# First layer: partial maxima written into the tile that is transposed, keys joined from their bank, row sums and squares on ScalarE

## The diff under test

Three things change in the first layer.

1. The maxima of two of the five score blocks went to a small tile of their own (mp), from which a reduction and a copy moved them into the tile that is transposed (mx). They are now written straight into mx, using its columns behind the first 32 for the partial ones, and one reduction joins the three partial maxima. The order of two parts inside the score banks is exchanged to match, and the copy is gone.
2. The keys' two halves were made separately (ScalarE the high one, VectorE the low one) and joined in two operations. Now VectorE first multiplies the high half with (row hi - row lo) and adds the positions, and then reads the bank itself: bank * row lo + that. The subtraction is gone, and the join stands ahead at the evacuation of the keys' bank.
3. Mean and variance of the rows loaded ahead (batches 1 to 3) were made by VectorE. Now ScalarE makes a pass over each 128 rows that sums them (14 steps before their batch), one small pass for the means, and a pass each that sums the squares of their distances from the mean (12 steps before). VectorE copies the means and makes variance plus epsilon from the sums.

```diff
-        kk = [sc.sb("k_hi", [P, S], F16), sc.sb("k_lo", [P, S], F16)]
+        kk = [sc.sb("k_hi", [P, S], F16), sc.sb("k_placed", [P, S], F16)]
...
-        STATS = {"n1": (-13, -12, -11, -10), "n2": (33, 33, 34, 34), "n3": (43, 43, 44, 44)}
+
+        FSUM, FSQ = -14, -12
+        STATS = {"n2": (33, 33, 34, 34), "n3": (43, 43, 44, 44)}
...
-                PARTS = (((0, 3, 0),), ((1, 3, 0),), ((0, 2, 0), (0, 0, 3 * P)), ((1, 2, 0), (1, 0, 3 * P)),
+                PARTS = (((0, 3, 0),), ((1, 3, 0),), ((0, 0, 0), (0, 2, P)), ((1, 0, 0), (1, 2, P)),
                          ((0, 1, 0), (1, 1, 2 * P)))
...
+                def sum_front(b, t):
+                    act.wait_ge(s_xf, 16 * b)
+                    if b > 1 or t > 0:
+                        act.wait_ge(*(s_fs, TT * (b - 1) + t) if t else (s_fq, TT * (b - 1)))
+                    act.activation(squares[:, :], xf[:, t, :], ACT.Identity, scale=1.0, bias=0.0,
+                                   accum_out=fsum[:, t:t + 1]).then_inc(s_fs, 1)
+
+                def square_front(b, t):
+
+                    if t == 0:
+                        act.wait_ge(s_fs, TT * b)
+                        act.activation(fmean[:, :], fsum[:, :], ACT.Copy, scale=1.0 / D).then_inc(s_fm, 1)
+                        act.wait_ge(s_fm, b)
+                    else:
+                        act.wait_ge(s_fq, TT * (b - 1) + t)
+                    act.activation(squares[:, :], xf[:, t, :], ACT.Square, scale=-1.0, bias=fmean[:, t:t + 1],
+                                   accum_out=fsq[:, t:t + 1]).then_inc(s_fq, 1)
...
-                    act.wait_ge(s_kb, 2 * b + i + 1)
+                    act.wait_ge(*((s_kd, b + 1), (s_kb, b + 1))[i])
...
+                        for k, work in ((FSUM, sum_front), (FSQ, square_front)):
+                            if i != 2 and at(n, k) is not None and at(n, k) > 0:
+                                work(at(n, k), i if i < 2 else i - 1)
...
+                    if u[0] == "n1":
+                        dve.wait_ge(s_fq, TT * u[1])
+                        dve.tensor_copy(mv[:, :, 0], fmean[:, :])
+                        dve.tensor_scalar(ve[:, :], fsq[:, :], 1.0 / D, EPS, ALU.mult, ALU.add).then_inc(s_ve, 1)
+                        return
...
-                def stack_keys(u):
+                def join_keys(u):
+
                     b = u[1]
-                    dve.wait_ge(s_kh, b + 1)
-                    dve.tensor_tensor(kk[1][:, :], bank_of(u)[:, :], kk[0][:, :], ALU.subtract).then_inc(s_kd, 1)
-
-                def join_keys(b):
                     if b >= 1:
                         dve.wait_ge(s_kr, 4 * b)
+                    dve.wait_ge(s_kh, b + 1)
+                    dve.scalar_tensor_tensor(kk[1][:, :], kk[0][:, :], row["place"][:, 0:1], posr[:, :],
+                                             ALU.mult, ALU.add).then_inc(s_kt, 1)
+                    dve.wait_ge(s_kt, b + 1)
+                    dve.scalar_tensor_tensor(kb[:, 0, :], bank_of(u)[:, :], row["lo"][:, 0:1], kk[1][:, :],
+                                             ALU.mult, ALU.add).then_inc(s_kd, 1)
+
+                def add_key_maxima(b):
                     dve.wait_ge(s_kd, b + 1)
-                    tiny(dve.scalar_tensor_tensor(kb[:, 1, :], kk[0][:, :], row["hi"][:, 0:1], posr[:, :],
-                                                  ALU.mult, ALU.add))
-                    dve.scalar_tensor_tensor(kb[:, 0, :], kk[1][:, :], row["lo"][:, 0:1], kb[:, 1, :],
-                                             ALU.mult, ALU.add).then_inc(s_kb, 1)
-
-                def add_key_maxima(b):
-                    dve.wait_ge(s_kb, 2 * b + 1)
                     dve.tensor_scalar(kb[:, 1, :], kb[:, 0, :], row["max"][:, 0:1], None, ALU.add).then_inc(s_kb, 1)
...
-                            ins = dve.tensor_reduce(mp[:, g % 2, GP * (i - 2) + pp, :],
+                            ins = dve.tensor_reduce(mx[:, g % 2, :].rearrange("p (o e a t) -> p e a t o", o=4, e=2, t=TT)[:, i - 2, pp, 0, :],
...
-                    m3 = mx[:, g % 2, 0:32].rearrange("p (h t) -> p h t", t=TT)
-                    ch.tick(dve.tensor_reduce(m3[:, :, 2], mp[:, g % 2, :, 0:3], AX.X, ALU.max))
-                    ch.settle()
-                    dve.tensor_copy(m3[:, :, 0], mp[:, g % 2, :, 3]).then_inc(s_mx, 1)
+                    m4 = mx[:, g % 2, :].rearrange("p (o h t) -> p h t o", o=4, t=TT)
+                    dve.tensor_reduce(m4[:, :, 2, 0], m4[:, :, 0, 1:4], AX.X, ALU.max).then_inc(s_mx, 1)
...
-                        if kind == "n1":
-                            dve.wait_ge(s_xf, 16 * b)
-                            statistics(t, xf)
-                        else:
-                            dve.wait_ge(s_ad, TT * add_no["a" + str(int(kind[1]) - 1), b] + t + 1)
-                            statistics(t, xb)
+                        dve.wait_ge(s_ad, TT * add_no["a" + str(int(kind[1]) - 1), b] + t + 1)
+                        statistics(t, xb)
...
-                    if at(n, FRONT["K"]) is not None:
-                        join_keys(at(n, FRONT["K"]))
...
+        ch.tick(dve.tensor_tensor(row["place"][:, :], row["hi"][:, :], row["lo"][:, :], ALU.subtract))
```

More of the change, by code:

```diff
@@ L255, in layer0 @@
         mx = sc.sb("mx", [P, 2, P])
-        mp = sc.sb("mp", [P, 2, 8, TT])
         mh = [sc.sb("m_hi", [32, 2, P], F16), sc.sb("m_lo", [32, 2, P], F16)]
@@ L275, in layer0 @@
         xl, yl = xf, on
+        squares = sc.sb("squares", [P, D])
+        fsum = sc.sb("front_sum", [P, TT])
+        fmean = sc.sb("front_mean", [P, TT])
+        fsq = sc.sb("front_squares", [P, TT])
         banks = [sc.ps(f"bank{i}", [P, S]) for i in range(8)]
@@ L285, in layer0 @@
         s_ve = sc.sem("s_variance")
+        s_fs = sc.sem("s_front_summed")
+        s_fm = sc.sem("s_front_mean")
+        s_fq = sc.sem("s_front_squared")
         s_pw = sc.sem("s_rstd")
@@ L300, in layer0 @@
         s_kd = sc.sem("s_keys_out")
+        s_kt = sc.sem("s_keys_hi_placed")
         s_kb = sc.sem("s_keys_both")
@@ L1042, in evacuate @@
                     elif kind == "K":
-                        stack_keys(u)
+                        join_keys(u)
                     elif kind == "V":
@@ L1243, in __init__ @@
         self.STORED = 16 * KT * G1 * UP // S
-        self.row = {n: keep.sb(f"row_{n}", [P, 1]) for n in ("hi", "lo", "pos", "max", "even", "odd")}
+        self.row = {n: keep.sb(f"row_{n}", [P, 1]) for n in ("hi", "lo", "pos", "max", "even", "odd", "place")}
     def prepare(self, sc):
```

## What the kernel has to compute

```python
def _layernorm(x, axis=-1, eps=1e-05):
    m = jnp.mean(x, axis=axis, keepdims=True)
    v = jnp.var(x, axis=axis, keepdims=True)
    return (x - m) / jnp.sqrt(v + eps)
...
# attention of the first layer: 32 heads of 16, one key and value head for all
q = (hidden_states @ Wq).reshape(b, s, NUM_HEADS, HEAD_DIM)
kv = hidden_states @ Wkv
k, v = (kv[..., :HEAD_DIM], kv[..., HEAD_DIM:])
scores = jnp.einsum('bqhd,bkd->bhqk', q, k) * scale
bias = slopes[:, None, None] * (pos[None, None, :] - pos[None, :, None])
scores = jnp.where(causal[None, None], scores + bias[None], -jnp.inf)
attn = jax.nn.softmax(scores, axis=-1)
out = jnp.einsum('bhqk,bkd->bqhd', attn, v).reshape(b, s, h)
return out @ Wo
...
x = x + _layernorm(_L0_attn_ref(_layernorm(x), Wq, Wkv, Wo))
x = x + _layernorm(_L0_ffn_ref(_layernorm(x), q_scales, q_vals, bias))
# then an attention and a ternary octonion feed-forward of a second layer, likewise
```

## Baseline

| | us |
|---|---|
| median of 3 executions (lowest, highest) | 2206.61 (2206.54, 2209.78) |
| the profiled execution | 2208.5 |
| its span in the profile | 2206.4 |
| TensorE matmuls busy, whole span | 2057.1 |
| VectorE busy, whole span | 1765.1 |
| ScalarE busy, whole span | 1389.4 |
| GpSimd busy, whole span | 936.4 |
| TensorE's matmuls waiting for the maxima that go to mp, 100 to 600 us | 13.6 |
| VectorE's query operation (q_lo from a bank, 128x512), mean of one | 0.750 |
| an exponential on ScalarE (128x512 from a bank), mean of one | 0.687 |

### One profiled run, no edit

One profiled execution on the slowest core, in us unless ns is written; L12 is line 12 of the kernel. 1 busy time (PEld: TensorE's weight loads), 2 busy tenths in 40 slices (PEclk: granted clock), 3 DMA queues, 4 the chain that ended last, 5 costly groups with the idle time before them and its releaser, 6 DMA issues. The chain is left out here.

```text
span 2206.4 us, 48583 instructions
## 1 busy us (share of the span) xinstructions
PE 2057.1 (93%) x18563; PEld 1245.8 (56%) x18563; DVE 1765.1 (80%) x3711; ACT 1389.4 (63%) x3037; POOL 936.4 (42%) x902
## 2 busy tenths in 40 slices
PE   8788989898868899999999999999999999888998
PEld 3466666566534566666666666666665665534443
DVE  5799998999776887778778878777877887977665
ACT  3465665656456787777777767767777776661222
POOL 0278787869843323323333232333323323253221
PEclk9999999999889999999999999999999999999999
DMA  6110101101122453454444344344344444420000
GB/s 240 47 36 17 55 17 35 48 14 44 45 96 54 80 98 65 91 101 80 72 90 92 70 92 92 61 101 90 62 95 86 73 83 82 98 71 23 35 20 38
DMA packets 390214, 153.81 MB, mean 70 GB/s; under 512 B 358544, under 2 KB 369424, under 8 KB 387936
## 3 DMA queue, kind: packets, MB, share of 16 engines
q1 hardware_dynamic: 389984, 150.71, 31.1%
HBM read 48.69 MB, written 11.53 MB: 27 GB/s over the span
## 5 line engine op out<-in xcount | busy, mean ns | idle before, releaser
L1902 POOL TENSOR_TENSOR q_in_sbuf<-q_in_sbuf,sinq 128x512 f32<-128x512 f32 x128 | 162.5, 1270 | 719.1 <-ACT q_in_sbuf L2034 598.3
L2046 ACT ACTIVATE xp<-xp,nm 128x128 f32<-128x128 f32 (+3 forms) x512 | 281.3, 550 | 199.1 <-DVE nm L2129 199.1
L1928 PE MATMUL bank<-xT_hi,weights_and_hi 128*128 128x512 f16 x1280 | 382.5, 381 | 6.0 <-PEq L103 3.3
L870 ACT ACTIVATE weights_and_hi<-bank,unit 128x512 f32<-128x512 f32 x320 | 213.4, 687 | 173.9 <-PE bank L669 169.8
L2011 ACT ACTIVATE probs_hi<-xp,rl 128x128 f16<-128x128 f32 (+3 forms) x512 | 245.1, 550 | 68.1 <-DVE rl L2149 64.3
L2098 DVE SCALAR_TENSOR_TENSOR probs_lo<-xp,rl,probs_hi 128x128 f16<-128x128 f32 (+3 forms) x512 | 282.3, 612 | 0.0
L2106 DVE TENSOR_TENSOR q1T_lo<-qf,q1T_hi 128x512 f16<-128x512 f32 x128 | 88.4, 690 | 222.2 <-ACT q1T_hi L2025 222.2
L2129 DVE CUSTOM_DVE_ANT_0 xp<-bank,mask,cs 128x128 f32<-128x128 f32 (+3 forms) x512 | 250.3, 544 | 0.0
L1928 PE MATMUL bank<-xT_lo,weights_and_hi 128*128 128x512 f16 x640 | 243.4, 380 | 0.0
L562 POOL CAST weights_and_hi<-weights_and_hi 128x1024 f16<-128x1024 f32 (+1 forms) x192 | 189.4, 1003 | 114.1 <-ACT weights_and_hi L870 113.8
L1928 PE MATMUL bank<-p1T_hi,v_hi 128*128 128x128 f16 x1280 | 221.9, 219 | 3.2 <-DMA p1T_lo<-probs_lo 3.2
(11 more groups left out here) (312 smaller groups left out, 5472.1 us busy)
## 6 DMA issues: line engine op xcount, KB each, us to landing
weights_and_hi<-in_wq SPq DMA_DIRECT2D x8, 1024.0 KB, 5.8
raw_o<-in_wo SPq DMA_DIRECT2D x8, 1024.0 KB, 5.9
x_front<-in_x SPq DMA_DIRECT2D x5, 1024.0 KB, 5.6
q_stack<-q_hi SPq DMA_DIRECT2D x64, 64.0 KB, 2.6
wup<-in_wup SPq DMA_DIRECT2D x3, 1024.0 KB, 12.1
fused_scratch<-weights_and_hi SPq DMA_DIRECT2D x12, 256.0 KB, 2.4
xb<-in_x SPq DMA_DIRECT2D x3, 1024.0 KB, 5.6
x_scratch<-xb SPq DMA_DIRECT2D x3, 1024.0 KB, 4.4
```

The source lines that it names most:

```text
L870: act.activation(px[:, p % 2, i, :], bank_of(("x", p, i))[:, :], ACT.Exp, scale=unit[:, 0:1]).then_inc(s_ed, 1)
L1902: pool.tensor_tensor(qs[:, i % 2, :], qs[:, i % 2, :], rope["sink" if u[0] == "k" else "sinq"][:, :], ALU.mult).then_inc(s_rot, 1)
L1928: ins = pe.matmul(out, lhs(a), rhs(c), start=(first and i == 0), stop=(last and i == 2))
L2046: ins = act.activation(x, x, ACT.Exp, scale=-1.0, bias=nm[:, m % 3, t:t + 1], accum_out=ls[:, m % 3, t:t + 1])
```

## Timing with the edit

Run time stayed within half a per cent, down by 0.3%.

The changed kernel took 2203.07 us (median of 10 executions, 2200.24 to 2206.62), the kernel before 2209.7 us in the same comparison (10 executions, 2204.81 to 2211.68). The ratio is 0.997, 95% interval 0.9962 to 0.9978: 6.6 us faster, between 4.9 and 8.4. That is faster beyond the measurement's uncertainty, and under half of the 15 us that were forecast. The spans of the two profiled executions are 2197.9 and 2206.4 us.

A forecast was written before the change was run, and what follows sets the result against it. VectorE was taken to bound the first layer's steady stretch, TensorE close behind. Of about 23 us taken off VectorE about 20 reach the end, less 5 of stalls is 15: 2206.6 - 15 is 2191.5 us, range 2183 to 2203.

The forecast's parts named there:

- the first term of the sum: First layer, VectorE: removing the copy of eight maxima takes off 9.6 us for 16 copies, 599 ns each.
- The VectorE terms as listed: First layer: maxima copy 9.6 us, statistics passes 8.1, aggregation about 1, keys' low-half subtraction 2.8, key join 2.3; about 23.
- About 20 of the 23 us: First layer: of 23 us taken off VectorE, about 20 shorten the kernel; the rest meets TensorE, which is close behind.
- 5 us of stalls: First layer: ScalarE's added passes delay exponentials, stalling TensorE and then VectorE, 5 us in all.
- three of four steps: First layer: sixteen ScalarE passes come four to a step, some 7 us of VectorE and 4 of ScalarE; three steps just fit.
- The crowded step: First layer: the step that also normalises four rows and evacuates two transposes overflows on ScalarE by 4 to 5 us.

## Review

### Why the prediction was wrong

The direction was right, the size was not: 15 us faster was forecast, 6.6 (4.9 to 8.4) was measured, and the 2203.07 us lie just outside the range, which ended at 2203. The kernel before ran at 2209.7 us in the comparison, not at the 2206.6 that the forecast was counted from.

**The main cause.** The step that failed is the first term of the sum: the copy of eight maxima, counted as 9.6 us of VectorE work taken away. Most of it was not work but a hold: VectorE could not run the copy while a GpSimd instruction ran. At one join the copy took 1.03 us and ended 0.03 us after GpSimd's subtraction; 13 of the 16 copies ended so, and the other three took 0.17 to 0.18 us, which makes about 2.8 us of own length for all 16 (an estimate from these three). With the copy gone, the large subtraction behind it is held in its place, 2.19 us in place of 1.21. Over the first layer these subtractions grew by 6.7 us, from 177.9 to 184.6, of which about 5.5 us at the 15 joins of the maxima that have one behind them. With the maxima's part alone changed, the subtractions grew by 4.6 us, VectorE waited 3.6 us more in the stretch of the 64 pairs, and the kernel took 0.7 us less (2.6 less to 1.3 more), not 8 or 9. When GpSimd's instruction beside the join was cut to 8 columns in the changed kernel, the subtractions behind 15 joins fell from 24.8 to 19.0 us, about what they were before the change (19.4); when the same instruction was cut two steps away, they stayed at 25.4. The prediction had the clue in its own words, "far more than 8 elements need", and didn't ask what the rest of the 599 ns was.

This is what the Trainium skill, "SBUF — State Buffer", section "Who interferes with whom", says of the two engines: a VectorE copy in a two-port mode contends with GpSimd, and so does a VectorE instruction with two SBUF inputs while GpSimd's instruction reads SBUF; the one that starts first blocks the other for its whole length, and a reduction on this chip never contends. The trace agrees: the held instructions are copies, subtractions and multiplications from SBUF, and the reductions of the score banks beside them keep means of 676 to 680 ns in every kernel. Whether the small copies ran in such a mode no run here shows; that they were held it does.

**The statistics.** Twelve passes and their aggregation were counted as about 9 us off VectorE. They are gone, but three copies of the means took 2.1 us, held like the other (694 ns each for four elements, each ending 0.02 to 0.03 us after a GpSimd instruction), and with the statistics alone moved the kernel took 0.9 us less (2.6 less to 1.1 more). At one place of that run VectorE, by then 1.3 us further ahead, waited 0.56 us for the queries and then met a GpSimd instruction, which held it 0.98 us where it had been free before. There the time taken off VectorE was lost again within two steps.

**The keys.** The subtraction's 2.8 us and a join of the keys' halves that falls towards 750 ns: this term held. The join took 751 ns every time. It had been held as well (1.53 us in three batches beside a GpSimd instruction, 0.75 in the first, where there was none), and an operation that reads a bank was not, so here the hold was removed, and handed on only once: in the last batch of the changed kernel the multiplication in front of the join took 1.43 us beside a GpSimd cast, and 0.74 to 0.75 in the others. With the keys alone changed the kernel took 5.5 us less (3.1 to 8.0) where the term said about 5 of VectorE work.

**How much reaches the end.** The VectorE terms as listed add up to 23.8 us, not 23, which changes little. "About 20 of the 23 us" was wrong mostly because only 12.6 us came off VectorE's busy time. Of the 9.8 that came off within the stretch of the 64 pairs, 3 us turned into VectorE's waiting (idle 37.5 to 40.6 us).

**ScalarE's price.** 5 us of stalls were counted against the change. With the 24 passes left out of the changed kernel it took 1.5 us less, with overlapping intervals, so the price was too high rather than too low; this error partly hid the first. The passes themselves took 0.63 and 0.71 us and not 0.81, the accumulator read 0.19 as said, and no table load came. That three of four steps "just hold" their passes did not come out of the forecast's own figures (4 us and four passes of 1 us are more than 7); with the shorter passes, which overlap with their reads, they nearly do. The crowded step and the one behind it cost 1.9 us in the profiles, not 4 to 5.

**Open.** With GpSimd's subtraction cut to 8 columns two steps away from the join, where the hold stays, the kernel was also some 6 us faster than the changed one, against 8 with the cut beside the join (the intervals overlap), while its profile shows only 0.5 us of that in the first layer. Whether that is another hold, GpSimd's own work near the layer's end, or variation between executions was not settled. TensorE's clock is open too: from 90 to 110 us it was granted at 0.89 before and 1.00 with the whole change, and 0.76 with the maxima's part alone, so the clock may have added to the whole change's gain and taken from that part's.

### What to carry to other kernels

Ask of a small instruction with a long mean what it was doing: put the other engine's timeline beside it, and if it ends where a GpSimd instruction ends, part of its time is a hold that the next instruction of VectorE may inherit (it did so in full at nine of 15 joins here). Count as gain at most its undisturbed length, here 0.2 us of 0.6. Operations that read a bank or reduce one were not held here, so an operand taken from the bank in place of SBUF (1336 to 751 ns) can be worth more than its shape says.

### What the runs showed of the hardware

- A hold by GpSimd is counted as busy time: a 128x8 copy took from 0.17 to 1.15 us, a 128x1024 subtraction from 1.16 to 2.32 us, by what GpSimd did at that moment.
- GpSimd's own lengths vary beside VectorE's too: its subtraction of 8 columns took 0.20 us at the join shown above, but 0.65 us on average over 15, and its 128x1024 casts took from 1.03 to 2.04 us. That VectorE held them is likely but was not tested by a run.
- One and the same key join of 128x512 took 0.75 us alone and 1.53 beside GpSimd with both inputs in SBUF, and 0.75 us with one of them in a bank, whatever GpSimd did.
